# An attention and expert block on one core: GpSimd's modulation held back by one chunk's rows, the first step's keys loaded in two parts, the last values computed among the first scores

## The chip, the cores and the metric

The kernel runs on one core of one Trainium2 chip. The metric is the device time of one execution in microseconds. A core has five engines that run their own instruction streams and meet at semaphores: TensorE (PE, matrix products into PSUM), VectorE (DVE), ScalarE (ACT), GpSimd (POOL) and SyncE (SP), which here issues nearly all transfers between the core's memory (SBUF) and the chip's memory.

## The reference

One adaptive-layer-norm block on x of shape (2, 2048, 256): a conditioned layer norm, 16-head attention of head size 16 with its own layer norm and a residual, a second conditioned layer norm and a mixture of 8 experts, 2 chosen for each row, with three layers each. Cut to the part that the change touches:

```python
mod = (_silu(c) @ wmod).reshape(2, 6, 1, -1)
sa, ca, ga, sb, cb, gb = (mod[:, i] for i in range(6))
h = _layernorm(x) * (1 + ca) + sa
# attention, on h:
xn = _layernorm(h) * ln_gamma + ln_beta
qkv = einsum('bsh,oh->bso', xn, W_qkv) + b_qkv          # q, k, v of 16 heads of 16
probs = softmax(q @ k.T / sqrt(16))                     # 2 batches x 16 heads, 2048 x 2048
ctx = probs @ v
x = x + ga * (h + ctx @ W_out.T + b_out)
# then _layernorm(x) * (1 + cb) + sb, the gate, top 2 of 8 experts, x + gb * experts
```

## The kernel before

The rows go in four chunks of 512 positions for each of the two batches. The stage before attention, which I call the front, does this for each chunk c: the vector engine takes the first layer norm's statistics (`first_norm`), ScalarE centres the rows into `h_tile` (`first_centred`, line 998), GpSimd multiplies by 1 + ca and adds sa in place (`modulate`, lines 1609 and 1611, one instruction for a batch each; `pair(c)` does both batches of chunk c + 1), the vector engine normalises again (`second_norm`: statistics, a chain of small instructions of lines 1198 to 1208 with ScalarE's square root inside, then eight instructions of line 1212 that write `y_tile`, four for a batch). TensorE transposes the rows (`turn`, line 686), ScalarE takes them out of PSUM into `xn_t` (`transposed`), and TensorE projects: `queries_keys` (line 698) into PSUM banks 2 to 5, `values` (line 707) into banks 6 and 7. Queries and keys are kept as two parts, high and rest: ScalarE writes the high part (`heads`, line 1013), the vector engine the rest (`split`, line 1244), both into the SBUF buffer `parts[b]`, which holds one chunk of one batch. SP writes `parts` to memory (`store_parts`, four transfers of 512 KB for a chunk and batch). ScalarE waits at line 1018 until the last chunk's writes of that buffer are down. The vector engine adds the bias to the values (line 1249) into `vall`. Between chunk 3's two batches the vector engine computes the gates (lines 1315 to 1326).

Attention then takes heads in groups of four (8 groups over both batches) and queries in chunks of 512: 32 steps, each of 32 fills. A fill is one pair of matmuls (`scores`, line 756: 128 queries by 512 keys for two heads) whose row maxima the vector engine takes (`maximum`, line 1338); the pair of PSUM banks alternates, so `scores(i)` waits for the maximum of fill i - 2. The maxima of a step become a row that is loaded beside the queries (`load_m`), and a second product (`scores_t`, line 769) with the maxima subtracted goes through ScalarE's exponential (line 1076) to the product with the values (`pv`, line 791). Scores run `AHEAD` = 40 fills in front of the rest: those 40 stand alone at the start of attention. The queries q6 and keys k6 lie with their parts in 16-row strips, six loads for a step's queries (64 KB each, `load_q`) and six for a group's keys (256 KB each, `load_k`).

The order is written out by hand on each engine. On SP, the loads of the first step come after the writes of chunk 3's first queries and keys; the rest of chunk 3's writes are behind them. GpSimd begins with three memsets and is then free to modulate a chunk as soon as ScalarE has centred it.

```python
    act.wait_ge(parts_out[b], c * (16 * 4))                       # heads(c, b), line 1018
    pool.wait_ge(ln1_done, c * B + (b + 1))                       # modulate(c, b), line 1608
    t, kb, r = u // 8, u // 2 % 4, u % 2                          # scores, maximum: queries outermost
    pe.wait_ge(max_done, i - 1)                                   # scores(i), line 753
```

Of the kernel before, what the change touches and what calls it, by code (L numbers as in the profile page):

```python
# [26 lines left out]
HEADS, HD = 16, 16  # L27
# [19 lines left out]
AHEAD = FILLS + 8  # L47
LOADS = TERMS * PAIRS
# [36 lines left out]
def build(nc, x, cols, rows, wmod, wqkv_t, wout_t, gate_t, w1, w2, w3, b3, ident, tri_b, ones_b, token, out):  # L85
# [12 lines left out]
    with ctx:  # L98
# [202 lines left out]

        def bank_of(i, j):

            return ps[:, ST_AT + at_narrow[ST, 2 * i + j] % 3, :]
# [133 lines left out]
        def _(sp):  # L438
# [27 lines left out]
            with sp.Fori(0, CHUNKS - 1) as c:  # L466
                for b in range(B):
                    store_parts(c, b)

# [5 lines left out]
            def load_k(g):  # L475
                for term, part in enumerate((0, 1, 0)):
                    for j in range(2):
                        at = 64 * j + term * HD
                        sp.dma_start(k6[at:at + HD, g % 2, :, :].bitcast(f32), heads_of(k_parts[part], g, j)).then_inc(k_in[g % 2], 16)
# [79 lines left out]

            store_last(0, first_out)  # L560
            store_last(1, first_out)
            sp.wait_ge(parts_out[0], 16 * 4 * (CHUNKS - 1))
            sp.wait_ge(first_out, 16 * 2)
            sp.wait_ge(fixed_done, 1)
            load_k(0)
            load_q(0)
            load_q(1)
            load_q(2)
            store_last(2, parts_out[0])
            store_last(3, parts_out[0])  # L570
            store_parts(CHUNKS - 1, 1)
            sp.wait_ge(parts_out[0], 16 * (4 * CHUNKS - 2))
# [80 lines left out]
        def _(pe):  # L653
# [58 lines left out]
            def project(c, first, last):  # L712

                if not first:
                    turn(c, 1, first)
                queries_keys(c, 0, first)
                if first:
                    turn(c, 1, first)
                for u in range(2):
                    values(c, 0, u, first)  # L720
                queries_keys(c, 1, first)
                values(c, 1, 0, first)
                if not last:
                    turn(c + 1, 0, False)
                values(c, 1, 1, first)
# [18 lines left out]
            def scores(i):  # L744

                n, u = i // FILLS, i % FILLS
                t, kb, r = u // 8, u // 2 % 4, u % 2
                if u == 0:
                    pe.wait_ge(q_in[n % 3], (n // 3 + 1) * (LOADS * 16))
                    if n % CHUNKS == 0:  # L750
                        pe.wait_ge(k_in[n // CHUNKS % 2], (n // CHUNKS // 2 + 1) * (LOADS * 16))
# [410 lines left out]
        def _(dve):  # L1162
# [76 lines left out]

            def split(c, b):  # L1240
# [6 lines left out]
                for u in range(2):  # L1247
                    dve.wait_ge(v_mm, c * (2 * B) + (2 * b + u + 1))
                    v.tensor_tensor(
                        vall[:, b * HEADS:(b + 1) * HEADS, ds(c * TILES + 2 * u, 2), 0:HD].rearrange(  # L1250
                            "p h t d -> p t h d"),
                        ps[:, 6 + u, :].rearrange("p (t h d) -> p t h d", t=2, d=HD),
                        on_two(rs[:, R_BV:R_BV + H], 2).rearrange("p t (h d) -> p t h d", d=HD),
                        ALU.add).then_inc(v_ready, 1)
# [56 lines left out]
            split(CHUNKS - 1, 0)  # L1311
# [16 lines left out]
            base = count[0]  # L1328
            split(CHUNKS - 1, 1)


            def maximum(i):
                n, u = i // FILLS, i % FILLS
                t, kb, r = u // 8, u // 2 % 4, u % 2
                dve.wait_ge(scores_mm, i + 1)
                if u == 0 and n > 1:
                    dve.wait_ge(top_done, n - 1)
# [452 lines left out]
```

## Time and profile before

| what | us |
|---|---|
| median of three runs | 1864.64 (1862.07 to 1867.03) |
| the profiled execution, its own time | 1863.34 |
| its span, first to last instruction | 1861.5 |
| TensorE busy in the span | 1703.7 (92%) |
| VectorE busy | 1628.9 (88%) |
| ScalarE busy | 1356.0 (73%) |
| GpSimd busy | 464.5 (25%) |
| mean granted TensorE clock | 0.949 of full |

The profile's chain of waits, which is followed back from the last instruction, is 79% TensorE, 8% VectorE, 3% ScalarE and 3% transfers. Three stages matter: the front to 139 us, the 40 fills that stand alone from 148 to 195 us, and the steady part of attention from 195 to about 1520 us; the experts follow. In a timeline row the columns are the start, the time from the first to the last of a run of like instructions, the engine, the line, the operation, the tile written and the tiles read, the shape and the count; in brackets stands the idle time before and what ended it.

### The profile page before, as it was taken

What the parts mean: (1) busy time and instruction counts of PE and PEld (TensorE: products, weight loads), DVE (VectorE), ACT (ScalarE), POOL (GpSimd) and SP (SyncE); (2) the same over time, 40 slices, a digit from 0 to 9 for tenths busy, and PEclk for the clock granted to TensorE, in tenths of its full rate; (3) what the DMA queues carried; (4) which work ended last, traced back from release to release, by engine and by line L of the source; (5) the groups of instructions that cost most, each with busy time, mean ns of one, the idle gap of its engine ahead of it and who ended that gap; (6) DMA issues with size and microseconds to landing.
All of it is one profiled execution on the core that took longest, in us unless ns stands there. A gap on an engine that the chain in (4) does not pass through costs nothing.

```text
span 1861.5 us, 36360 instructions
## 1 busy us (share of the span) xinstructions
PE 1703.7 (92%) x14364; PEld 782.1 (42%) x14364; DVE 1628.9 (88%) x2093; ACT 1356.0 (73%) x2490; POOL 464.5 (25%) x544
## 2 busy tenths in 40 slices
PE   6795999999999999999999999999999954399995
PEld 3462333333333333333333333333333443398984
DVE  7878999999999999999999999999997366388883
ACT  4430688888888888888888888888888723256662
POOL 3401132222232222231100000100000047356666
PEclk9895899999999999999999999999999976699997
DMA  4477123342264343226413111400000033689994
GB/s 162 132 184 135 30 79 118 73 125 76 82 127 114 113 75 112 76 82 143 125 41 64 30 30 52 76 26 13 13 13 11 16 115 122 228 252 293 248 273 59
DMA packets 130487, 192.72 MB, mean 104 GB/s; under 512 B 21702, under 2 KB 98060, under 8 KB 125836
## 3 DMA queue, kind: packets, MB, share of 16 engines
q1 hardware_dynamic: 113708, 168.75, 32.5%
q0 software_dynamic: 16608, 21.64, 6.0%
q8 instruction: 113, 1.85, 0.4%
q14 instruction: 58, 0.48, 0.1%
HBM read 91.53 MB, written 93.81 MB: 100 GB/s over the span
## 4 chain that ended last, share of the span: by engine, by line
PE 79%; DVE 8%; ACT 3%; DMA 3%; POOL 2%; issue 2%; SPq 1%; POOLq 0%; DVEq 0%; ACTq 0%
PE ps L791 30%; PE ps L769 24%; PE ps L756 12%; PE ps L901 8%; DVE small L1338 2%; POOL out L1740 2%; PE ps L698 1%; DMA out<-xs,t 1%; ACT t L1076 1%; PE ps L921 1%; ACT t L1056 1%; PE ps L707 1%; POOL sorted_rows L1722 1%; DVE small L1189 1%; DMA q<-q_parts 1%
## 5 line engine op out<-in xcount | busy, mean ns | idle before, releaser
L1338 DVE TENSOR_REDUCE small<-ps 128x2 f32<-128x1024 f32 x1024 | 1247.5, 1225 | 41.2 <-PE ps L756 36.2
L1076 ACT ACTIVATE t<-ps 128x512 f32<-128x512 f32 x1024 | 555.4, 595 | 87.1 <-PE ps L769 70.6
L1076 ACT ACTIVATE prob<-ps 128x512 f32<-128x512 f32 x1024 | 556.4, 597 | 77.1 <-PE ps L769 60.4
L769 PE MATMUL ps<-q,k 50*128 50x512 f32 x2048 | 533.5, 498 | 2.5 <-DMA q<-mrows 2.4
L756 PE MATMUL ps<-k,q 48*128 48x512 f32 x2048 | 440.1, 411 | 22.0 <-DVE small L1338 13.1
L769 PEld LDWEIGHTS ps<-q,k 50*128 50x128 f32 x2048 | 209.3, 183 | 429.3 <-ACT t L1076 197.4
L791 PE MATMUL ps<-t,vall 128*17 128x256 f32 x4096 | 321.7, 386 | 8.5 <-ACT t L1056 8.3
L791 PE MATMUL ps<-prob,vall 128*17 128x256 f32 x4096 | 320.9, 385 | 0.4 <-ACT prob L1076 0.4
L756 PEld LDWEIGHTS ps<-k,q 48*128 48x128 f32 x2048 | 210.9, 191 | 41.6 <-DVE small L1338 31.5
L1644 POOL CAST mparts<-small 128x8 fp32r<-128x8 f32 x64 | 10.5, 193 | 730.6 <-DVE small L1345 730.6
L1740 POOL DMA_INDIRECT out<-xs,t x92 | 149.7, 1627 | 101.2 <-DVE xs L1566 40.3
L791 PEld LDWEIGHTS ps<-t,vall 128*17 128x17 f32 x4096 | 68.9, 95 | 196.4 <-ACT t L1076 101.5
L791 PEld LDWEIGHTS ps<-prob,vall 128*17 128x17 f32 x4096 | 68.0, 95 | 186.9 <-ACT t L1076 89.9
L1133 ACT ACTIVATE ht_h<-ps 128x512 fp32r<-128x512 f32 x46 | 25.0, 596 | 99.0 <-PE ps L921 99.0
L1679 POOL TENSOR_TENSOR call<-call,t 128x512 f32<-128x512 f32 x16 | 20.5, 1279 | 281.6 <-DMA t<-rec_rows 281.6
L1522 DVE TENSOR_TENSOR hid_l<-t,hid_h 128x512 fp32r<-128x512 f32 x92 | 63.7, 693 | 30.3 <-ACT t L1148 29.5
L901 PE MATMUL ps<-wx,hid_h 128*128 128x256 f32 x368 | 79.6, 287 | 2.1 <-DVE hid_l L1522 2.1
L1144 ACT ACTIVATE hid_h<-ps,wx 128x512 fp32r<-128x512 f32 x92 | 63.5, 690 | 21.7 <-PE ps L901 15.2
L1722 POOL DMA_INDIRECT sorted_rows<-hrow,idx x64 | 66.5, 1039 | 34.1 <-issue 18.3
L901 PEld LDWEIGHTS ps<-wx,hid_h 128*128 128x128 f32 x368 | 63.9, 192 | 3.3 <-DVE hid_l L1522 2.8
L698 PE MATMUL ps<-call,t 128*128 128x512 f32 x128 | 59.9, 624 | 4.7 <-ACT call L1006 4.7
L1148 ACT ACTIVATE t<-ps,wx 128x512 f32<-128x512 f32 x92 | 62.7, 681 | 0.0
(193 smaller groups left out, 1383.2 us busy)
## 6 DMA issues: line engine op xcount, KB each, us to landing
sorted_rows<-pad_row SPq DMA_DIRECT2D x72, 520.0 KB, 6.1
wx<-w_parts SPq DMA_DIRECT2D x23, 1538.0 KB
k<-k_parts SPq DMA_DIRECT2D x48, 256.0 KB, 9.4
q<-q_parts SPq DMA_DIRECT2D x192, 64.0 KB, 2.8
hs<-sorted_rows SPq DMA_DIRECT2D x23, 520.0 KB, 10.1
q_parts<-parts SPq DMA_DIRECT2D x16, 512.0 KB, 5.1
k_parts<-parts SPq DMA_DIRECT2D x16, 512.0 KB, 6.9
raw<-w SPq DMA_DIRECT2D x24, 256.0 KB
```

Of the source, the lines that this page charges most:

```text
L698: last = mm(ps[:, 2 + o, :], wqkv[:, k, o * P:(o + 1) * P], xn_t[:, b, k, :], start=(k == 0), stop=(k == KC - 1))
L756: last = mm(pair_of(i)[:, j, :], q6[h, n % 3, r, t * P:(t + 1) * P], k6[h, n // CHUNKS % 2, r, kb * CHUNK:(kb + 1) * CHUNK], start=True, s ...
L769: mm(bank_of(i, j), k6[h, n // CHUNKS % 2, r, k * P:(k + 1) * P], q6[h, n % 3, r, :], start=True, stop=True).then_inc(st_mm[j], 1)
L791: last = mm(ps[32 * j:32 * j + VW, ACC, c], vall[:, g * QUAD + j, k, :], prob[k % 2][:, j, c], start=(k == 0 and half == 0), stop=(k == ST ...
L901: last = mm(o, stationary[a](k), moving[m](k), start=(n == 0), stop=(n == 3 * KC - 1 and not more))
L1076: nc.scalar.activation(prob[k % 2][:, 2 * r + j, :], bank_of(i, j), ACT.Exp, scale=HD ** -0.5).then_inc(exp_done, 1)
L1144: nc.scalar.activation(hid_h[:, l, b, fo, :], bank, ACT.Relu, bias=bias)
L1148: nc.scalar.activation(h_full[:, j % 2, :], bank, ACT.Relu, bias=bias).then_inc(relu_out, 1)
L1338: v.tensor_reduce(mx[n % 2][:, t, r, :, kb], pair_of(i), AX.X, ALU.max).then_inc(max_done, 1)
L1522: v.tensor_tensor(hid_l[:, l, b, fo, :], h_full[:, j % 2, :], hid_h[:, l, b, fo, :].bitcast(f32), ALU.subtract).then_inc(low_out, 1)
L1722: g.indirect_dma_start(sorted_rows[:, :], bass.IndirectOffsetOnAxis(idx[:, k, c, j:j + 1], 0), hrow[:, c % 2, j, :], None).then_inc(rows_o ...
L1740: g.indirect_dma_start(out, bass.IndirectOffsetOnAxis(tokx[:, s % RING, t:t + 1], 0), ys[:, s % RING, t, :], None, compute_op=ALU.add).the ...
```

## The change

GpSimd's first memset waits until the vector engine has copied the condition (`cond_done`). `pair(c)` for c of 1 and 2 waits until the first batch of chunk c's normalised rows is written (`y_ready`). SP loads the first step's keys in two parts: three chunks of them, with that step's queries, once chunk 2 of batch 0 is in memory, and the last chunk of keys, with the queries of the next two steps, behind all writes of chunk 3. In step 0 the fills run over key chunks outermost, so that the fourth chunk of keys is wanted from fill 24 on. The values of chunk 3 leave `project` and are computed behind fills 2, 4, 6 and 8; their addition on the vector engine goes behind the maxima of the same fills. The gates come ahead of both splits of chunk 3. The wait for all splits of chunk 3 moves from the first fill to the second, which is the first that writes banks of the projections.

```diff
+VALUES_AT = (2, 4, 6, 8)
+        def score_of(i):
+            n, u = i // FILLS, i % FILLS
+            if n:
+                return n, u // 8, u // 2 % 4, u % 2
+            return n, u // 2 % 4, u // 8, u % 2
+
+        def keys_loaded(g, i):
+            more = 0 if g % 2 else (0 if i < FILLS - 8 else 1)
+            return (g // 2 + 1 + more) * (LOADS * 16)
...
-            with sp.Fori(0, CHUNKS - 1) as c:
+            with sp.Fori(0, CHUNKS - 2) as c:
                 for b in range(B):
                     store_parts(c, b)
+            store_parts(CHUNKS - 2, 0)
...
+            sp.wait_ge(parts_out[0], 16 * 4 * (CHUNKS - 1))
+            sp.wait_ge(fixed_done, 1)
+            load_k(0, slice(0, S - CHUNK))
+            load_q(0)
+            store_parts(CHUNKS - 2, 1)
             store_last(0, first_out)
             store_last(1, first_out)
-            sp.wait_ge(parts_out[0], 16 * 4 * (CHUNKS - 1))
-            sp.wait_ge(first_out, 16 * 2)
-            sp.wait_ge(fixed_done, 1)
-            load_k(0)
-            load_q(0)
-            load_q(1)
-            load_q(2)
             store_last(2, parts_out[0])
             store_last(3, parts_out[0])
             store_parts(CHUNKS - 1, 1)
+            sp.wait_ge(first_out, 16 * 2)
+            load_k(0, slice(S - CHUNK, S))
+            load_q(1)
+            load_q(2)
...
                 queries_keys(c, 1, first)
-                values(c, 1, 0, first)
                 if not last:
+                    values(c, 1, 0, first)
                     turn(c + 1, 0, False)
-                values(c, 1, 1, first)
+                    values(c, 1, 1, first)
...
-            for b in range(B):
-                pe.wait_ge(parts_ready[b], 4 * CHUNKS)
             for i in range(AHEAD):
+                if i == 1:
+                    for b in range(B):
+                        pe.wait_ge(parts_ready[b], 4 * CHUNKS)
                 scores(i)
+                if i in VALUES_AT:
+                    at = VALUES_AT.index(i)
+                    values(CHUNKS - 1, at // 2, at % 2, False)
...
             base += 6 * LN
-            split(CHUNKS - 1, 0)
...
             base = count[0]
+            split(CHUNKS - 1, 0)
             split(CHUNKS - 1, 1)
...
                 maximum(i)
+                if i in VALUES_AT:
+                    at = VALUES_AT.index(i)
+                    split_values(CHUNKS - 1, at // 2, at % 2)
...
+            pool.wait_ge(cond_done, KC)
             g.memset(vall[:, :, :, HD:VW], 1.0).then_inc(fills, 1)
...
             def pair(c):
+                if c:
+                    pool.wait_ge(y_ready, c * B + 1)
                 for b in range(B):
                     modulate(c + 1, b, c * B + (b + 1))
```

On SP, the stretch around the first step's loads before (L464 and L558 are the writes of `parts`, L479 the key loads, L486 the query loads; what an instruction waits for stands in brackets):

```order
L558 DMA q_parts<-parts 128x2x512 [waits parts_ready0]
L558 DMA k_parts<-parts 128x2x512 [waits parts_ready0]
L479 DMA k<-k_parts 16x2x2048 [waits fixed_done,first_out,parts_out0]
L479 DMA k<-k_parts 16x2x2048 x5
L486 DMA q<-q_parts 16x2x512 x18
```

and the same stretch now (L477 and L573 are the writes, L493 the keys, L501 the queries):

```order
L477 DMA k_parts<-parts 128x2x512 x2
L493 DMA k<-k_parts 16x2x1536 [waits fixed_done,parts_out0]
L493 DMA k<-k_parts 16x2x1536 x5
L501 DMA q<-q_parts 16x2x512 x6
L477 DMA q_parts<-parts 128x2x512 [waits parts_ready1]
L477 DMA q_parts<-parts 128x2x512
L477 DMA k_parts<-parts 128x2x512 x2
L573 DMA q_parts<-parts 128x2x512 [waits parts_ready0]
```

The first loads now wait for `parts_out0` alone and stand ahead of the writes of chunk 2's second batch (`parts_ready1`), which stood ahead of everything shown in the first piece.

On the vector engine, the end of the front before (L1325 and L1326 are the last gates, L1244 the split of chunk 3's second batch, L1249 its values, L1338 the maxima):

```order
L1325 TENSOR_TENSOR t<-mod,rs 128x256
L1326 TENSOR_TENSOR gah<-t,mod 128x256 [waits dve_step]
L1244 SCALAR_TENSOR_TENSOR parts<-ps,cs,parts 128x512 [waits part1_ready,gates_done]
L1244 SCALAR_TENSOR_TENSOR parts<-ps,cs,parts 128x512 [waits part1_ready] x3
L1249 TENSOR_TENSOR vall<-ps,rs 128x2x16x16 [waits v_mm] x2
L1338 TENSOR_REDUCE small<-ps 128x2 [waits scores_mm] x34
```

and now (L1350 and L1351 the gates, L1275 the splits, L1264 the values, L1363 the maxima):

```order
L1350 TENSOR_TENSOR t<-mod,rs 128x256
L1351 TENSOR_TENSOR gah<-t,mod 128x256 [waits dve_step]
L1275 SCALAR_TENSOR_TENSOR parts<-ps,cs,parts 128x512 [waits part1_ready,gates_done]
L1275 SCALAR_TENSOR_TENSOR parts<-ps,cs,parts 128x512 [waits part1_ready] x7
L1363 TENSOR_REDUCE small<-ps 128x2 [waits scores_mm] x3
L1264 TENSOR_TENSOR vall<-ps,rs 128x2x16x16 [waits v_mm]
L1363 TENSOR_REDUCE small<-ps 128x2 [waits scores_mm] x2
L1264 TENSOR_TENSOR vall<-ps,rs 128x2x16x16 [waits v_mm]
```

All eight splits of chunk 3 now stand behind the gates, and four additions of values stand between the first maxima.

## Rows read from the trace of the kernel before

**Rows 1.** Windows: busy us of PE, PEld, DVE, ACT, POOL, clock, transfers.

```profile
56.00:64.60 8.60, 0.00 (x0) 0.00 (x0) 8.15 (x11) 2.52 (x5) 6.99 (x3) 0.73 0.00 1
...
112.00:113.00 1.00, 1.00 (x3) 0.38 (x2) 1.00 (x4) 0.66 (x2) 0.00 (x0) 1.00 0.40 100
...
120.00:130.00 10.00, 10.00 (x33) 5.90 (x32) 4.79 (x10) 2.77 (x5) 0.00 (x0) 1.00 0.95 264
...
139.00:148.00 9.00, 0.18 (x1) 0.00 (x0) 1.90 (x4) 0.00 (x0) 0.00 (x0) 0.66 1.01 132
148.00:195.00 47.00, 32.39 (x85) 12.14 (x86) 45.47 (x41) 1.55 (x2) 13.04 (x12) 0.50 0.59 117
195.00:1520.00 1325.00, 1299.86 (x12368) 478.74 (x12365) 1241.46 (x1139) 1142.11 (x2129) 208.48 (x363) 0.99 0.27 71
```

**Rows 2.** Chain of waits, 120 to 200 us: start, duration, engine or transfer.

```profile
123.51 6.80 DMA k_parts<-parts
...
135.42 12.39 DMA q<-q_parts
...
148.89 38.55 DVE small L1338 x34
```

**Rows 3.** Timeline of the vector engine, second normalisation of chunk 1.

```profile
54.85 1.17 DVE L1198 TENSOR_SCALAR small<-small 128x8 f32<-128x8 f32 x1
...
56.53 1.91 DVE L1202 TENSOR_TENSOR small<-small 128x8 f32<-128x8 f32 x1
58.47 2.26 DVE L1204 TENSOR_TENSOR small<-small 128x8 f32<-128x8 f32 x1
60.77 0.17 DVE L1206 TENSOR_SCALAR small<-small 128x8 f32<-128x8 f32 x1
60.98 2.19 DVE L1208 TENSOR_TENSOR small<-small 128x8 f32<-128x8 f32 x1
```

**Rows 4.** Timeline of GpSimd in the same stretch, its first and last of four.

```profile
53.63 2.36 POOL L1609 TENSOR_TENSOR call<-call,mod 128x1024 f32<-128x1024 f32 x1 [4.18 <-ACT call L998]
...
60.79 2.35 POOL L1611 TENSOR_TENSOR call<-call,mod 128x1024 f32<-128x1024 f32 x1
```

**Rows 5.** Timeline of the vector engine, the rest of the front.

```profile
42.31 2.73 DVE L1244 SCALAR_TENSOR_TENSOR parts<-ps,cs,parts 128x512 fp32r<-128x512 f32 x4 [4.68 <-ACT parts L1013]
...
107.03 2.70 DVE L1189 BATCH_NORM_STATS2 small<-call 128x6 f32<-128x256 f32 x8
...
112.00 2.67 DVE L1212 TENSOR_SCALAR call<-call,small 128x256 f32<-128x256 f32 x8
...
129.58 0.49 DVE L1317 TENSOR_SCALAR mod<-mod 128x256 f32<-128x256 f32 x2
...
136.98 2.73 DVE L1244 SCALAR_TENSOR_TENSOR parts<-ps,cs,parts 128x512 fp32r<-128x512 f32 x4
139.62 1.28 DVE L1249 TENSOR_TENSOR vall<-ps,rs 128x512 f32<-128x512 f32 x2
```

**Rows 6.** Timelines of the vector engine and of GpSimd, the first 13 us.

```profile
5.79 3.44 DVE L1179 COPY t<-small 128x256 f32<-128x256 f32 x2
...
12.63 0.17 DVE L1198 TENSOR_SCALAR small<-small 128x8 f32<-128x8 f32 x1
...
5.38 3.51 POOL L1602 MEMSET k<- 32x4096 f32 x1
```

**Rows 7.** Timeline of TensorE, where chunks 1 and 2 begin.

```profile
64.64 1.97 PE L686 MATMUL ps<-idf,call 128*128 128x128 f32 x8 [8.69 <-DVE call L1212]
...
92.27 1.09 PE L686 MATMUL ps<-idf,call 128*128 128x128 f32 x8 [2.35 <-DVE call L1212]
93.20 1.89 PE L707 MATMUL ps<-t,call 128*128 128x256 f32 x8
...
95.89 7.03 PE L698 MATMUL ps<-call,t 128*128 128x512 f32 x16
```

**Rows 8.** Timeline of ScalarE: centring of chunk 2.

```profile
51.48 4.04 ACT L998 ACTIVATE call<-xs,small,rstd 128x256 f32<-128x256 f32 x8 [1.43 <-DVE small L1225]
```

More of the change, by code:

```diff
@@ L464, in store_parts, with load_k @@
                     sp.dma_start(dst.rearrange("r p s -> p r s"), parts[:, b, o].bitcast(f32)).then_inc(parts_out[b], 16)
-            with sp.Fori(0, CHUNKS - 1) as c:
+            with sp.Fori(0, CHUNKS - 2) as c:
                 for b in range(B):
                     store_parts(c, b)
+            store_parts(CHUNKS - 2, 0)
             def heads_of(a, g, j):
                 return a[g * (QUAD * HD):(g + 1) * (QUAD * HD), :].rearrange("(r j d) s -> j d r s", r=PAIRS, j=2)[j]
-            def load_k(g):
+            def load_k(g, keys=slice(0, S)):
                 for term, part in enumerate((0, 1, 0)):
@@ L478, in load_k @@
                         at = 64 * j + term * HD
-                        sp.dma_start(k6[at:at + HD, g % 2, :, :].bitcast(f32), heads_of(k_parts[part], g, j)).then_inc(k_in[g % 2], 16)
+                        sp.dma_start(k6[at:at + HD, g % 2, :, keys].bitcast(f32), heads_of(k_parts[part], g, j)[:, :, keys]
+                                     ).then_inc(k_in[g % 2], 16)
             def load_q(n):
@@ L718, in project @@
                     turn(c, 1, first)
-                for u in range(2):
-                    values(c, 0, u, first)
+                if not last:
+                    for u in range(2):
+                        values(c, 0, u, first)
                 queries_keys(c, 1, first)
-                values(c, 1, 0, first)
                 if not last:
+                    values(c, 1, 0, first)
                     turn(c + 1, 0, False)
-                values(c, 1, 1, first)
+                    values(c, 1, 1, first)
             turn(0, 0, True)
@@ L744, in scores @@
             def scores(i):
-                n, u = i // FILLS, i % FILLS
-                t, kb, r = u // 8, u // 2 % 4, u % 2
-                if u == 0:
+                n, t, kb, r = score_of(i)
+                if i % FILLS == 0:
                     pe.wait_ge(q_in[n % 3], (n // 3 + 1) * (LOADS * 16))
-                    if n % CHUNKS == 0:
-                        pe.wait_ge(k_in[n // CHUNKS % 2], (n // CHUNKS // 2 + 1) * (LOADS * 16))
+                if i % FILLS == 0 and n % CHUNKS == 0 or i == FILLS - 8:
+                    pe.wait_ge(k_in[n // CHUNKS % 2], keys_loaded(n // CHUNKS, i))
                 if i >= 2:
@@ L1238, in second_norm, with split_values @@
                     last.then_inc(y_ready, 1)
+            def split_values(c, b, u):
+                dve.wait_ge(v_mm, c * (2 * B) + (2 * b + u + 1))
+                v.tensor_tensor(
+                    vall[:, b * HEADS:(b + 1) * HEADS, ds(c * TILES + 2 * u, 2), 0:HD].rearrange(
+                        "p h t d -> p t h d"),
+                    ps[:, 6 + u, :].rearrange("p (t h d) -> p t h d", t=2, d=HD),
+                    on_two(rs[:, R_BV:R_BV + H], 2).rearrange("p t (h d) -> p t h d", d=HD),
+                    ALU.add).then_inc(v_ready, 1)
             def split(c, b):
@@ L1246, in split @@
                                            ALU.subtract).then_inc(parts_ready[b], 1)
[L1247 to L1254, printed above, removed]
+                if c < CHUNKS - 1:
+                    for u in range(2):
+                        split_values(c, b, u)
             dve.wait_ge(x_in[0], 16 * B)
@@ L1328, in _ @@
             base = count[0]
+            split(CHUNKS - 1, 0)
             split(CHUNKS - 1, 1)
             def maximum(i):
-                n, u = i // FILLS, i % FILLS
-                t, kb, r = u // 8, u // 2 % 4, u % 2
+                n, t, kb, r = score_of(i)
                 dve.wait_ge(scores_mm, i + 1)
-                if u == 0 and n > 1:
+                if i % FILLS == 0 and n > 1:
                     dve.wait_ge(top_done, n - 1)
```

## The prediction

> **What bounds the kernel now.** I read the busy time by stage first, then the chain of waits from 120 to 200 us, then the timelines of each engine before 150 us. From 195 to 1520 us TensorE is busy nearly all the time [rows 1]; nothing in that stage is changed, so I look for the effect before it. The chain there reads backwards like this [rows 2]. The vector engine takes the row maxima of the first 40 fills (a fill is one pair of score matrices, line 756) one after another, 34 of them in 38.55 us, 1.134 each; nothing later can start before them. The first begins at 148.89, once the queries q have landed at 135.42 + 12.39 = 147.81; their loads stood behind the store of the last keys, down at 123.51 + 6.80 = 130.31. So until 148 the end is set by a round trip through memory, and TensorE, whose projections end at 139.2, sits idle [rows 1].
>
> Ahead of the round trip is the front: four chunks of normalise, transpose, project, split. Its clearest waste is at 54.85 to 63.14 [rows 3]: four instructions on 8 numbers each, of lines 1198, 1202, 1204 and 1208, take 1.17, 1.91, 2.26 and 2.19 us where the one of line 1206, which falls between two GpSimd instructions, takes 0.17. Each long one ends within 0.04 us of the end of a GpSimd instruction (53.63 + 2.36 = 55.99 against 56.02; 60.79 + 2.35 = 63.14 against 63.17) [rows 3, 4]. They are held until GpSimd lets go. TensorE waits 8.69 us for their result and then runs at half clock (1.2 instead of 2.4 GHz) [rows 1, 7].
>
> **The change part by part.** I call y(c) the normalised rows of chunk c, QK the query and key projections of a batch, store(c, b) the four writes of them to memory. All times are of the profiled execution: span 1861.5, its own time 1863.34 (1.84 lie around the span, and stay), which is 1.3 under the median of the runs shown, 1864.64.
>
> *The memsets at the start wait for the condition.* The copies of line 1179 end at 9.23 only because a memset holds them until 8.89 [rows 6]; free of it they would end near 4. But the three memsets (two of 3.51, one of about 1, 8.1 with their gaps) then run from 4.1 to 12.3 and can hold the next instruction of that kind (line 1198, ending at 12.8 now [rows 6]) until there. Gain 0.45; bounds 0 and 1.4, the latter if it slips between two memsets and line 1206 alone is held. I take 0.45.
>
> *GpSimd's second and third pair wait for y of the chunk before.* In the second normalisation the excess is 1.00 + 1.74 + 2.09 + 2.02 = 6.85; ScalarE is busy with line 998 until 51.48 + 4.04 = 55.5 [rows 8], so its root comes 0.5 earlier and not 1.0: gain 6.4, and TensorE's transposes start at 58.3 instead of 64.64. TensorE then has waited 2.3 us and not 8.7. A wait of 2.35 us left it at full clock (92.27: eight transposes in 1.09; at 64.64 the same eight took 1.97) [rows 7], so transposes, values and transposes take 3.8 as at 92.27 to 95.89, not 6.2: gain 8.8 at QK of chunk 1, now at 62.1. Two QK of 6.9 and three value blocks of 1.75 (1.89 and 7.03 with the tail) follow without a gap, to 81.0. There y(2) must be ready. GpSimd's pair now runs from 58.2 to 67.8 (9.5 us, as before), late for nothing: the next normalisation starts when the first batch's values of chunk 1 are added, 62.1 + 6.9 + 3.5 + 0.7 = 73.2, and undisturbed it needs 6.4 to its first finished batch (107.03 to 112.00, and half of 2.67) [rows 5]: 79.6, before TensorE's 81.0. The 2.35 of waiting at 92.27 goes too: 92.27 - 81.0 = 11.3 in all. What is late next is TensorE itself; 1.4 us is the margin. Bounds: 6.4 (the dense stretch gives the rest back) and 11.3; I take 11.3, since each piece has its row. From here on all moves by 11.3.
>
> *Loads of the first step in two parts.* The writes of chunk 2, batch 0, were down by about 112.9, when their traffic ends [rows 1]; 11.3 earlier is 101.6. SP issues the keys of three chunks and q of one step at once: 1.18 + 0.39 MB. The old loads took from 130.31 to 147.81 for 1.57 + 0.39 MB, 112 GB/s [rows 2]: now 14.0 us, landed at 115.6. That is before TensorE is free: its projections ended at 139.2 [rows 1]; less 11.3, less four value blocks of about 1.75 that move behind, plus 1.2: 122.1. The 1.2 is because the gates (7.4 us, 129.58 to 136.98) [rows 5] now precede the split of chunk 3 on the vector engine. So the round trip leaves the chain. But store(2, 1), queued behind these loads on SP, is what ScalarE waits for before it may overwrite the second batch's buffer (line 1018). 2.1 MB at the 264 GB/s of the stores from 120 to 130 [rows 1], 7.9 us, behind 115.6: 123.5. Then one ScalarE copy, taken as long as a split, 0.7, and four splits, 2.7 [rows 5]: 126.9, and only then the second fill and the first maximum may start. Gain 148.89 - 126.9 = 22.0. Bounds: 25.3 if the store overtakes the loads (the last split is then set by TensorE: 122.1 + 1.5), 18.0 if it runs at two thirds of its pace.
>
> The last keys and q of the next steps stand behind the stores of chunk 3 on SP: some 4.2 MB of stores from 123.5 (16 us), then 0.39 MB each (3.5 us): last keys at 143, q at 147. They are needed at fill 24 (126.9 + 23 x 1.134 + 2.6 = 155.6) and fill 32 (164.7): hidden, with 12 us of cover; past that, each microsecond costs one.
>
> *The last values among the first scores.* Four splits of 0.64 enter the row of maxima: 2.6 us [rows 5] at least. TensorE's block of eight matmuls takes 1.75 at full clock [rows 7], so about 3.5 at half. At full clock it fits beside the maxima. At half, two fills take 0.8 + 0.8 + 3.5 = 5.1 where two maxima take 2.27 (0.8: 32.39 us busy for some 41 fills at half clock [rows 1]): 2.8 lost for each block, 11.2 for four. TensorE waits from 122.5 to 126.9 around the first fill, 4.4 us, between the 2.35 that left the clock at full and the 8.69 that did not [rows 1, 7]. I take one block slow and three fast: 2.8 + 3 x 0.64 = 4.7; bounds 2.6 and 11.2.
>
> *The sum.* 1863.34 - 0.45 - 22.0 + 4.7 = 1845.6; the 11.3 is inside the 22.0. I predict 1845.6.
>
> **The rivals.** *The freed rows are held again* (chance 8%). GpSimd now starts as the first batch of y is done, and four instructions of line 1212 for the second batch are still to come. If GpSimd holds them as it holds line 1198, three of the four wait out 2.36 each: 6.1 more each time (3 x 2.36 less their own 1.0). So y(2) is at 79.6 + 6.1 against 81.0, 4.7 late, and its second batch, normally 1.3 behind and wanted 2.8 behind, another 4.6: 9.3 of the 11.3. Time 1855. For it: line 1198 is the same operation. Against it: 256 elements take 0.33 in line 1212 and under 0.25 in line 1317, so line 1212 runs at the single rate, and the single-stream line 1244 at 42.31 is as long beside GpSimd (2.73 for four) as alone [rows 5].
> The Trainium skill (SBUF — State Buffer, Who interferes with whom) says that a tensor_scalar from SBUF to SBUF can take a two-port mode and is then blocked for the whole GpSimd instruction, which read for line 1212 is this rival; it adds that two SBUF inputs are held by a GpSimd instruction that reads SBUF, and with that, on lines 1202, 1204 and 1208, the trace agrees (1.91 to 2.26 us).
>
> *Half clock through all four value blocks* (12%): 11.2 instead of 4.7, 1852. For it: the scores of now run at half clock from 148 to 195 [rows 1]. Against it: with the blocks TensorE has no gaps, and after the wait before 64.64 it was back at full clock by 92.27 [rows 7].
>
> *The held instructions are not GpSimd's doing* (5%): the front gains nothing, store(2, 0) is down at 112.9, loads at 126.9, store(2, 1) at 134.8, the first maximum at 138.2: 10.7 - 4.7 + 0.45, so 1857. Against it stand the common ends above.
>
> *Slower: the loads hold store(2, 1) back* (5%). The second batch of chunk 3 now waits for a store behind 1.57 MB of loads to 16 rows; before, it did not. At 40 GB/s they would land at 140.9, the store at 148.8, the first maximum at 152.2: 3.3 later than now, plus 4.7, less 0.45: 1871. It decides from a landing of store(2, 1) at about 141 on, where the 22.0 is down to 4.3; the loads run at 112 GB/s above, and the traffic from 139 to 148 at 132 [rows 1], so it needs a third of that.
>
> **How the numbers follow.** The forecast has 70%, with a range of its own of 1840 to 1850 (25.3 and 2.6 at one end, 18.0 and 4.7 at the other). The range of 8 in 10 takes in the first three rivals, and the bounds at the fast end (1.4, 25.3 and 2.6 would be 1839): 1838 to 1857. A change under 0.3%, 5.6 us, cannot be told from none here. Faster by more: the forecast, the first two rivals and most of the third, 92%. Within: part of the third and of the last, 4%. Slower: 4%.
>
> **What would show it.** Right: the small instructions of the second normalisation at 0.17 us and TensorE's wait at 55.9 about 2.3 long; first transposes of y(2) near 80.5 without a wait; the first maximum near 126.4, released by the splits and not by a load; ScalarE's last group of line 1013 waiting for a write to memory; maxima 3 to 9 spread by 3 to 7 us; the stage behind as long as now, 1325. Wrong: TensorE waiting for q or keys at fill 0 or 24, lines 1198 to 1212 still longer than 0.4 us, a first maximum after 130, or a stage behind 195 that has changed its length.

## The result, and the profile after

The changed kernel takes 1855.84 us (median of five runs, 1853.54 to 1856.76) where the kernel before took 1865.0 beside it: a ratio of 0.9955, with a 95% interval of 0.9942 to 0.9968. On a second chip it was 0.9967 (0.9956 to 0.9979). So it is faster, by about half a per cent, but the forecast was 1845.6: of the 17.7 us forecast for the profiled execution (1863.34 to 1845.6), 7.5 came (the profiled execution after takes 1855.84, its span 1854.0).

The page's busy times (us, share of the span, instructions) answer to the table of before:

```profile
PE 1706.0 (92%) x14364; PEld 783.7 (42%) x14364; DVE 1624.7 (88%) x2093; ACT 1355.5 (73%) x2490; POOL 463.1 (25%) x544
```

No engine has more than 5 us less or more to do than before; what moved is when they wait. The timeline of the vector engine after, at the second normalisation of chunks 1, 2 and 3 (line 1233 is the former line 1212; columns as before):

```profile
54.49 0.17 DVE L1219 TENSOR_SCALAR small<-small 128x8 f32<-128x8 f32 x1
...
55.53 0.17 DVE L1223 TENSOR_TENSOR small<-small 128x8 f32<-128x8 f32 x1
...
56.14 0.17 DVE L1229 TENSOR_TENSOR small<-small 128x8 f32<-128x8 f32 x1
56.34 8.83 DVE L1233 TENSOR_SCALAR call<-call,small 128x256 f32<-128x256 f32 x8
...
83.94 8.83 DVE L1233 TENSOR_SCALAR call<-call,small 128x256 f32<-128x256 f32 x8
...
111.51 2.67 DVE L1233 TENSOR_SCALAR call<-call,small 128x256 f32<-128x256 f32 x8
```

The four instructions that took 1.17 to 2.26 us [rows 3] take 0.17, as forecast. The eight that follow now take 8.83 us in chunks 1 and 2. In chunk 3, where GpSimd is idle, they take 2.67, as they did before [rows 5]. GpSimd's timeline and TensorE's at chunk 1 show why, and who pays:

```profile
57.80 2.46 POOL L1638 TENSOR_TENSOR call<-call,mod 128x1024 f32<-128x1024 f32 x1 [8.72 <-DVE call L1233]
60.34 2.34 POOL L1640 TENSOR_TENSOR call<-call,mod 128x1024 f32<-128x1024 f32 x1
62.63 2.39 POOL L1638 TENSOR_TENSOR call<-call,mod 128x1024 f32<-128x1024 f32 x1
```

```profile
57.78 1.18 PE L703 MATMUL ps<-idf,call 128*128 128x128 f32 x8 [2.22 <-DVE call L1233]
58.74 3.54 PE L724 MATMUL ps<-t,call 128*128 128x256 f32 x8
65.22 1.76 PE L703 MATMUL ps<-idf,call 128*128 128x128 f32 x8 [2.94 <-DVE call L1233]
66.78 8.09 PE L715 MATMUL ps<-call,t 128*128 128x512 f32 x16
...
117.88 7.03 PE L715 MATMUL ps<-call,t 128*128 128x512 f32 x16
...
187.75 0.80 PE L786 MATMUL ps<-q,k 50*128 50x512 f32 x2 [1.43 <-DMA q<-mrows]
```

The last two had stood here before:

```profile
118.38 7.03 PE L698 MATMUL ps<-call,t 128*128 128x512 f32 x16
...
194.35 0.79 PE L769 MATMUL ps<-q,k 50*128 50x512 f32 x2 [1.40 <-DMA q<-mrows]
```

The first batch's four instructions are done at 56.34 + 4 x 0.334 = 57.68, GpSimd starts at 57.80, and the eighth ends at 56.34 + 8.83 = 65.17, just behind the end of GpSimd's third instruction (62.63 + 2.39 = 65.02). That is the time of one held instruction of line 1233 for each of GpSimd's first three. TensorE's first wait is 2.22 us, as forecast (2.3), but the block of values behind it takes 3.54, where the forecast had 1.89, its full-clock row [rows 7]. Then TensorE waits a second time, 2.94 us, for the second batch's rows, and comes back at half clock: eight transposes in 1.76 and the sixteen projections, slow at first, in 8.09, where 1.09 and 7.03 are the full-clock rows [rows 7]. Chunk 2 repeats it. Chunk 3's first projections start at 117.88, against 118.38 before: of the 11.3 us forecast for the front, 0.5 came, and 0.35 of that stands already before chunk 1 (the splits at 42.31 before [rows 5] start at 41.96 now) and belongs to the memsets.

The chain of waits after, over the rest of the front and the first fills (start, duration, engine or transfer):

```profile
83.94 8.85 DVE call L1233 x8
...
105.84 7.12 DMA k_parts<-parts
...
120.04 13.84 DMA k_parts<-parts
133.90 0.70 ACT parts L1034
134.62 2.73 DVE parts L1275 x4
137.35 1.14 DVE small L1363
...
152.53 28.28 DVE small L1363 x25
```

From 105.84 on it runs as the forecast said: the writes of chunk 2's second batch land behind the loads at 133.88, then one copy of ScalarE, four splits, and the first maximum, no longer behind a load of q [rows 2]. By the vector engine's timeline it starts at 137.26 (as are the times of the first maximum below), 11.6 earlier than the 148.89 of before, where 22.0 was forecast. TensorE's transposed scores, the first work behind the 40 fills, start at 187.75 against 194.35: 6.6 earlier, so 5.0 of the 11.6 went back among the first maxima, where 4.7 was forecast. The stretch of 1325 us behind that is as busy as before:

```profile
187.00:1512.00 1325.00, 1299.42 (x12364) 478.06 (x12365) 1240.23 (x1139) 1140.65 (x2127) 207.16 (x363) 0.99 0.27 71
```

TensorE's 1299.42 stands beside 1299.86 [rows 1]. The loss lies in the front.

### The profile page after: what moved, and what is told of

Same layout as the page of the kernel before. It is cut to its first block, busy times and chain, and to the rows that moved or that the text cites. A ratio compares the mean times of both kernels' runs of the same rounds, so it can differ in the third digit from the quotient of the medians.

```text
span 1854.0 us, 36354 instructions
## 1 busy us (share of the span) xinstructions
PE 1706.0 (92%) x14364; PEld 783.7 (42%) x14364; DVE 1624.7 (88%) x2093; ACT 1355.5 (73%) x2490; POOL 463.1 (25%) x544
## 4 chain that ended last, share of the span: by engine, by line
PE 79%; DVE 8%; DMA 3%; ACT 3%; issue 2%; POOL 2%; SPq 1%; POOLq 0%; DVEq 0%; ACTq 0%
PE ps L808 30%; PE ps L786 24%; PE ps L773 12%; PE ps L922 8%; DVE small L1363 2%; POOL out L1772 2%; DMA out<-xs,t 1%; ACT t L1097 1%; DMA k_parts<-parts 1%; DVE call L1233 1%; PE ps L942 1%; ACT t L1077 1%; PE ps L715 1%; POOL sorted_rows L1754 1%; PE ps L877 1%
## 5 line engine op out<-in xcount | busy, mean ns | idle before, releaser
L1363 DVE TENSOR_REDUCE small<-ps 128x2 f32<-128x1024 f32 x1024 | 1247.8, 1225 | 33.8 <-PE ps L773 28.9
L1544 DVE TENSOR_TENSOR ht_l<-ps,ht_h 128x512 fp32r<-128x512 f32 x46 | 29.6, 686 | 37.8 <-ACT ht_h L1154 37.7
```

The source lines that it names most:

```text
L1363: v.tensor_reduce(mx[n % 2][:, t, r, :, kb], pair_of(i), AX.X, ALU.max).then_inc(max_done, 1)
L1544: v.tensor_tensor(ht_l[:, b, k, :], ps[:, 2 * b + k, 0:SLOT], ht_h[:, b, k, :].bitcast(f32), ALU.subtract).then_inc(ht_low, 1)
```

## The experiments

Theory A: GpSimd holds the second batch's four instructions of line 1233, and that alone eats the front's gain; the other steps of the forecast hold. Its rivals were that the front is bound elsewhere (B), that line 1233 is slow for another reason (C), and, for the rest of the change, that the values among the scores are free or cost what the trace shows. Four runs went together on one chip, four on a second, and four on a third. The kernel before had a median of 1866.42, 1862.86 and 1862.22 on them, so ratios are compared across chips and microseconds within one.

**The pair waits for both batches.** The change with one number altered:

```diff
-                    pool.wait_ge(y_ready, c * B + 1)
+                    pool.wait_ge(y_ready, c * B + B)
```

> The changed kernel with one number altered: GpSimd's pair waits for both batches of the normalised rows of the chunk, not for the first alone. Theory A (GpSimd holds the four instructions of line 1233 that write the second batch, and this eats the front's gain): the groups of eight of line 1233 take 2.67 us again where they took 8.83, TensorE's projections of chunk 1 follow its transposes with a gap of about a microsecond and not 2.94, chunk 2 starts near 81 instead of 86.8, chunk 3's first projections near 107 instead of 117.9, the first writes of chunk 2 are down near 102, the first maximum is near 126.4 instead of 137.3, and the time is 1845 to 1847. Rival B (the front is bound elsewhere, and a pair that starts 1.3 us later still becomes the next wait): line 1233 is short again, but chunk 3 starts where it does now and the time stays at 1855 to 1857. Rival C (line 1233 is slow for another reason, such as TensorE's or ScalarE's traffic beside it): it still takes 8.8 us, and the time is 1856.

Measured: 1850.14 us, ratio 0.9921 (0.9907 to 0.9934). Its timelines of the vector engine and of TensorE:

```profile
56.32 2.67 DVE L1233 TENSOR_SCALAR call<-call,small 128x256 f32<-128x256 f32 x8
...
127.65 3.48 DVE L1363 TENSOR_REDUCE small<-ps 128x2 f32<-128x1024 f32 x3
```

```profile
57.75 1.26 PE L703 MATMUL ps<-idf,call 128*128 128x128 f32 x8 [2.27 <-DVE call L1233]
58.81 3.45 PE L724 MATMUL ps<-t,call 128*128 128x256 f32 x8
...
62.97 7.03 PE L715 MATMUL ps<-call,t 128*128 128x512 f32 x16
...
81.88 1.04 PE L703 MATMUL ps<-idf,call 128*128 128x128 f32 x8
...
107.93 7.03 PE L715 MATMUL ps<-call,t 128*128 128x512 f32 x16
...
127.88 0.80 PE L773 MATMUL ps<-k,q 48*128 48x512 f32 x2 [3.99 <-DVE parts L1275]
```

Line 1233 is back at 2.67, and TensorE has no wait from 57.75 on until chunk 3's split. Chunk 3's first projections are 10.45 us earlier than before (118.38 - 107.93), 0.35 of it by the memsets, and the first maximum stands at 127.65 against a forecast of 126.4. B and C fall. What is missing from the 11.3 goes with TensorE's clock: behind a wait of 2.27 us eight matmuls of values took 3.45, where I had taken 1.89 from the row behind a wait of 2.35 [rows 7]. In a later profile of the same front at full clock (the first of the two in the last section) these projections start at 106.28, 12.1 earlier than before. The profiled execution's own time is 1849.17, 3.6 over the forecast of 1845.6 and over the 1845 to 1847 expected here: 1.2 of it is the first maximum, and the rest lies behind it. What follows the start of the transposed scores lasts 1669.5 us here and 1668.8 to 1670.4 in the other three profiles of this chip, against 1667.2 and 1666.3 in the traces of before and after, whatever the front did. Why is open: in the runs below it lasts 1666.0 to 1671.6 us, and two profiles on one chip whose transposed scores start within 0.01 us of each other (174.84 and 174.85) differ there by 1.5.

**The kernel before with that wait alone**, for both batches:

```diff
             def pair(c):
+                if c:
+                    pool.wait_ge(y_ready, c * B + B)
```

> The kernel before with the pair's wait alone, for both batches; loads, values and memsets as before. Theory A: the front alone gains about 11 us, the loads are down at about 136.5 instead of 147.8, the first maximum is near 137.6, and the time is about 1852 (11.3 under the kernel before). Rival B (the front is bound elsewhere): no gain, 1863 to 1865.

Measured: 1855.76, ratio 0.9948 (0.9934 to 0.9961), 10.7 us by the medians, and the first maximum at 139.72 where 148.89 was. The first maximum is 9.2 earlier where 11.3 was expected: TensorE's first wait is 3.87 us here and not 2.3, the eight matmuls of values behind it take 3.18, and chunk 3's first projections start 9.5 earlier (108.87). So the old order of loads and values passes nearly all of the front's gain on, and this one wait is worth as much as the whole change.

**The kernel before with the wait as the change has it**, for the first batch:

```diff
             def pair(c):
+                if c:
+                    pool.wait_ge(y_ready, c * B + 1)
```

> The kernel before with the pair's wait alone, for the first batch as the change has it. Theory A: chunk 1's short chain is free, the second batch is held instead, and what is left is the 0.5 us that the front of the changed kernel gained: 1862 to 1864, no difference that can be measured. Rival (the wait as written does bring the gain, and the new order of the loads gives it back): about 1852.

Measured: 1865.37 against 1866.42, ratio 0.9989 (0.998 to 0.9998): within the 0.3% that cannot be told from none. Line 1212 shows the hold again, in both chunks:

```profile
56.68 8.82 DVE L1212 TENSOR_SCALAR call<-call,small 128x256 f32<-128x256 f32 x8
...
85.04 8.84 DVE L1212 TENSOR_SCALAR call<-call,small 128x256 f32<-128x256 f32 x8
```

**The changed kernel without the wait:**

```diff
-                if c:
-                    pool.wait_ge(y_ready, c * B + 1)
```

> The changed kernel without the pair's wait; the other parts stay. Theory A: the wait as written moves the end by 0.5 us, so the time is 1856 to 1857, and the 9.2 us gained come from the loads in two parts (about 13.5 at the first maximum) less the values among the scores (about 5). The small instructions of lines 1219 to 1229 take 1.2 to 2.3 us again and those of line 1233 2.67 for eight. Rival (the wait carries most of the 9.2): 1862 or more.

Measured: 1858.08, ratio 0.9957 (0.9943 to 0.997), the same as the change itself. The first maximum stands at 137.42 where the change has 137.26; that is 11.5 earlier than before, where 13.5 was expected. The long small instructions are back, and the eight rows are free:

```profile
58.13 2.26 DVE L1225 TENSOR_TENSOR small<-small 128x8 f32<-128x8 f32 x1
...
62.85 2.67 DVE L1233 TENSOR_SCALAR call<-call,small 128x256 f32<-128x256 f32 x8
```

These two runs and the change say one thing: the wait for the first batch moves the hold from the chain to the rows, and its worth is nil with the new order and with the old one. Chunk 3's first projections start at 117.73 without it and at 117.88 with it in the new order, at 118.38 and 119.03 in the old.

**The change once more**, on the second chip, to stand beside the runs that follow.

> The changed kernel as it is, once more, on the chip of the runs below, so that its distance from the waiting for both batches is read on one chip. Where the kernel before takes 1866.4, the ratio 0.9955 gives 1858, and theory A (the first maximum of the version that waits for both batches is 9.6 us earlier, 127.65 against 137.26) asks that it stands 8 to 10 us above that version's 1850.1. If it stands only 5 to 6 above, part of the 9.6 us is given back after the first maxima.

Measured: 1856.68, ratio 0.9967 (0.9956 to 0.9979). The both-batches version ran on another chip, so the distance from it is told by ratios alone: 0.9967 or 0.9955 against 0.9921, 6 to 9 us of some 1865.

**The values of chunk 3 back in the projections**, the wait as in the change:

```diff
-VALUES_AT = (2, 4, 6, 8)
+VALUES_AT = ()
...
-                if not last:
-                    for u in range(2):
-                        values(c, 0, u, first)
+                for u in range(2):
+                    values(c, 0, u, first)
...
-                if c < CHUNKS - 1:
-                    for u in range(2):
-                        split_values(c, b, u)
+                for u in range(2):
+                    split_values(c, b, u)
```

> The changed kernel with the values of chunk 3 computed in the projections again, as before the change; the pair's wait stays at the first batch. If the values among the first scores cost the 5.0 us that the trace after shows between the first maximum and the end of the 40 fills, while in the projections they delay TensorE's first fill from 137.5 to about 139 and the first maximum from 137.3 to about 140.2: about 2 us faster than the changed kernel, 1855 to 1856 where that takes 1858. Rival (they hide beside the maxima, as the change has it): 2 to 3 us slower, 1860 to 1861.

Measured: 1852.96, ratio 0.9948 (0.9932 to 0.9965), 3.7 us under the change on the same chip (about 2 was expected). The first maximum moves from 137.35 to 139.73, 2.4 later, but no addition and no block of TensorE stands among the maxima, and the transposed scores start at 185.20 instead of 187.78. The 3.7 us alone are under the 0.3% (5.6 us) that cannot be told from none; with the 2.6 us of the traces beside them, and the next run, they say that moving the values cost time.

**Both edits**: the wait for both batches, and the values in the projections.

> Both edits: the pair waits for both batches, and the values of chunk 3 stay in the projections. If the values among the scores cost 4.8 us and delay nothing else, the first maximum comes at about 130.2 instead of 127.65 and the time is about 2 us under the 1850.1 of the version with the wait alone: 1848. Rival (they are free among the maxima): 1852 to 1853.

Measured: 1843.04, ratio 0.989 (0.9872 to 0.9907): 13.6 us under the change on the same chip, where about 10 was expected. On the third chip the same kernel ran once more:

> The version with the wait for both batches and all values of chunk 3 in the projections once more, on the chip of the run above: ratio 0.989 to the kernel before by the run before this one.

Measured: 1841.87, ratio 0.9883 (0.9862 to 0.9904). The chain of waits in this second profile:

```profile
108.11 6.87 PE ps L715 x16
114.98 3.45 PE ps L724 x16
118.44 6.87 PE ps L715 x16
125.30 3.47 PE ps L724 x16
...
128.79 0.69 DVE vall L1263
129.48 15.84 DVE small L1361 x14
```

By TensorE's timeline chunk 3's first projections start as in the version with the wait alone (107.95 against 107.93), and it works on without a gap to 128.8; the first maximum comes at 129.40. The four blocks of values, 7.0 us, put it back by only 1.75, because they stand where TensorE had waited 1.39 us for chunk 3's splits and 3.99 at the second fill. Among the maxima the same four cost 4.8: the transposed scores start at 174.85 here and at 177.92 there.

**The first chunk of keys alone ahead of the writes**, with the wait for both batches and the values among the scores:

The lines on SP are these; TensorE's waits for the keys follow them and are not shown:

```diff
-            load_k(0, slice(0, S - CHUNK))
+            load_k(0, slice(0, CHUNK), k_first)
             load_q(0)
             store_parts(CHUNKS - 2, 1)
+            load_k(0, slice(CHUNK, S - CHUNK))
```

> The pair waits for both batches, and SP loads the first step's keys in three parts: the first chunk of keys with the queries, then the writes of chunk 2's second batch, then chunks two and three, and the fourth as in the change. If the writes queued behind 1.57 MB of loads hold the first maximum (the writes land at 124.3 and TensorE waits 4.0 us for the splits), they land near 118, TensorE's wait shrinks to about 1.5 us, the first maximum is near 125.5 instead of 127.65, the first block of values runs at full clock and not in 3.73 us, and the time is 3 to 4 us under 1850.1: 1846 to 1847. Rival (those writes are not what ends last, or the second part of the keys is late at fill 8): 1850 or more, with TensorE waiting for k at the ninth fill.

Measured: 1842.79, ratio 0.9885 (0.9866 to 0.9905). Timelines of ScalarE and TensorE:

```profile
119.88 1.27 ACT L1038 ACTIVATE parts<-ps,cs 128x512 fp32r<-128x512 f32 x2 [4.27 <-DMA k_parts<-parts]
```

```profile
125.04 0.49 PE L777 MATMUL ps<-k,q 48*128 48x512 f32 x2 [1.23 <-DVE parts L1279]
126.08 0.80 PE L777 MATMUL ps<-k,q 48*128 48x512 f32 x2 [0.55 <-DVE small L1367]
126.81 3.27 PE L726 MATMUL ps<-t,call 128*128 128x256 f32 x8
```

ScalarE's wait for the writes ends at 119.88 instead of 124.29, TensorE's wait shrinks from 3.99 to 1.23, and the first maximum comes at 124.81 instead of 127.65: the writes queued behind 1.57 MB of loads were what held it, as the forecast had it. Two things missed. The ratio was below the 0.9921 by 6 to 7 us, more than the 3 to 4 expected; the transposed scores start 3.3 earlier (174.58 against 177.92), and the rest lies behind them or between the two chips, which no run separates. And the first block of values was mostly at half clock again (3.27), though TensorE had waited only 1.23 and 0.55 us before it.

**That order, with only two blocks of values among the scores:**

```diff
-VALUES_AT = (2, 4, 6, 8)
+VALUES_AT = (2, 4)
...
-                    values(CHUNKS - 1, at // 2, at % 2, False)
+                    values(CHUNKS - 1, 1, at, False)
```

> The version with the first chunk of keys alone ahead of the writes, and of chunk 3's four blocks of values only the second batch's two among the scores (behind fills 2 and 4); the first batch's two go back into the projections, where TensorE waited 1.4 us for a split. If the values cost only what they add to the row of maxima, and TensorE alone ends the front: projections end at 123.5, first maximum near 125, two additions of 0.6 and up to 1.8 us for a first block at half clock: 40th maximum 1 to 2 us ahead of the version with all values in the projections and the second-batch wait, and the time 1 to 2 us under that one's ratio of 0.989 to the kernel before, about 0.988. Rival (the block at half clock eats it): the same as that one, 0.989 to 0.990.

Measured: 1841.67, ratio 0.9882 (0.9862 to 0.9903), against 1841.87 for the version with all values in the projections on the same chip. The rival came: the two cannot be told apart, and their transposed scores start within 0.01 us of each other (174.84 and 174.85): the first maximum is 2.8 earlier (126.58, where 125 was expected), and the two blocks among the scores, the first of them 2.85 us long, give 2.8 back. The simplest of these versions, one number and the values where they were, is as good as any, some 20 us under the kernel before.

**Line 1233 in halves.** Each instruction cut into two of 128 elements; the rest is the change.

```diff
-                        last = centred(y_tile[:, b, t, :], h_tile[c % 2][:, b, t, :], b, t)
+                        for w in (slice(0, H // 2), slice(H // 2, H)):
+                            last = centred(y_tile[:, b, t, w], h_tile[c % 2][:, b, t, w], b, t)
```

> The changed kernel with each instruction of line 1233 cut into two of 128 elements, to see what its 0.33 us is made of. If it is time per element (the reading on which the prediction rested), the sixteen halves of chunk 3, with GpSimd idle, take about 2.7 us together, as the eight whole ones; if most of it is a fixed cost for each instruction, 4.0 to 4.5 us. Beside GpSimd's pair, in chunks 1 and 2, the second batch now has eight instructions for four GpSimd instructions to hold: if each is held until the GpSimd instruction beside it ends, the group ends with the pair, in 11 us or more where the eight took 8.83.

One execution was timed, at 1865.76 us. Measured in its trace, in chunk 1 beside GpSimd and in chunk 3 without it:

```profile
56.31 12.72 DVE L1233 TENSOR_SCALAR call<-call,small 128x128 f32<-128x128 f32 x16
...
120.24 4.19 DVE L1233 TENSOR_SCALAR call<-call,small 128x128 f32<-128x128 f32 x16
```

Sixteen halves take 4.19 us where eight wholes took 2.67. One whole is 0.334, one half 0.262, so 128 elements cost 0.072 and, on a straight line through these two sizes, each instruction has 0.19 besides. The elements of line 1233, the former 1212, run at 0.56 ns each; the 0.33 that I read as a slow rate is mostly a fixed part. The Trainium skill (VectorE: DVE Perf Modes, The TRN2 errata — SBUF-src ops pay a fixed extra latency per instruction) says that vector instructions that read SBUF run slower than specified by a fixed cost for each instruction and not by a factor; a fixed part of 0.19 us in this pair of rows fits that. Beside GpSimd the group now outlasts all four of its instructions (69.03 against 68.18).

**A memset beside line 1233.** The both-batches version, with one memset of 3.51 us moved from the start to chunk 1, behind the first batch's rows (the lines that it leaves at the start, and the counts of its semaphores, are not shown):

```diff
+                if c == 1:
+                    pool.wait_ge(y_ready, c * B + 1)
+                    g.memset(k6[32:64, 0, :, :].bitcast(f32), 1.0).then_inc(fixed_done, 1)
+                    pool.wait_ge(fixed_done, 2)
```

> The version with the wait for both batches, with the memset of the keys' strip at rows 32 to 64 (3.51 us, writes only) moved from the start to chunk 1, behind the first batch's normalised rows, so that it stands beside the second batch's four instructions of line 1233. If any GpSimd instruction on this memory holds line 1233, the eight take 5 to 6 us in chunk 1 and 2.67 in chunks 2 and 3; if only an instruction that also reads does, 2.67 in all three. In the first 13 us the small instruction of line 1219 is no longer held to the end of a second 3.51 us memset and takes 0.17.

One execution was timed, at 1851.18 us. Measured in its trace, in the vector engine's timeline (start, chunk 1, chunk 2) and in GpSimd's:

```profile
11.78 0.17 DVE L1219 TENSOR_SCALAR small<-small 128x8 f32<-128x8 f32 x1
...
55.82 5.94 DVE L1233 TENSOR_SCALAR call<-call,small 128x256 f32<-128x256 f32 x8
...
81.14 2.67 DVE L1233 TENSOR_SCALAR call<-call,small 128x256 f32<-128x256 f32 x8
```

```profile
57.26 3.71 POOL L1643 MEMSET k<- 32x4096 f32 x1 [8.69 <-DVE call L1233]
```

GpSimd's memset ran from 57.26 for 3.71 us, to 60.97; the eight took 3.3 us more than alone, and a GpSimd instruction that only writes is enough for that. The start shows the same with the sign turned: without the second long memset the small instruction of line 1219 takes 0.17, where the change has 0.57.

## Why the prediction was wrong

**The step that failed** is the cost of GpSimd's new wait. The first rival, the freed rows held again, had its mechanism, its place and its price (1855), and I gave it 8%. I set it aside on two rows, and neither carried it. "256 elements take 0.33 in line 1212 and under 0.25 in line 1317, so line 1212 runs at the single rate": a duration of one size does not separate a rate from a fixed part, and in halves 0.19 of the 0.33 comes out as fixed. The other row, line 1244 as long beside GpSimd as alone, is a different operation: I called it single-stream, but it reads two, `ps` and `parts`, one of them from PSUM. What was like for like, line 1198 held for 1.17 us [rows 3], stood on the rival's side: lines 1198 and 1212 are both tensor_scalar from SBUF to SBUF. The Trainium skill (SBUF — State Buffer, Who interferes with whom) says that such an instruction can take a mode with two ports, and is then blocked for the whole of a GpSimd instruction that came first; the trace agrees with it for line 1233, 8.83 us against 2.67.

So the term was nothing and not 11.3 (the 0.5 of the front is the memsets' 0.35 and a rest too small to read), even less than the 2.0 that the rival left, since TensorE also lost its clock twice (8.09 and 7.84 for projections that take 7.03). That the time came within 1 us of the rival's 1855 is in part luck: the first maximum came 1.5 us later than the rival's sum has it (135.7), and what follows the start of the transposed scores was 0.9 shorter than before.

**The memsets.** Forecast 0.45 from line 1198, held till about 12.3. Line 1219 was held to 12.45 (11.88 + 0.57), and the normalisation ends 0.35 earlier. Right.

**The loads in two parts.** The order of events was right: the splits release the first maximum, and they wait for the writes that are queued behind the loads. From the landing of the first writes to the first maximum the forecast had 25.3 us (101.6 to 126.9); the both-batches version took 24.6 (103.02 to 127.65), the change 24.3 (112.96 to 137.26). The 22.0 held the 11.3 of the front; without it 11.6 came, 0.35 of that from the memsets, and the version without the wait has its first maximum at the same place (137.42).

**The values among the scores.** Forecast 4.7, one block slow and three fast: 5.0 in the change, 4.8 with the both-batches wait, and the first block alone at half clock (3.78 us against 1.99 for each of the others). The term was right. What I did not ask is whether the move was worth it: I took four blocks off TensorE's front, where it waited for the splits anyway, so that with a fast front they cost 1.75 in their old place and not 7.

**The third rival** (the front gains nothing) had the first maximum at 138.2 and the time at 1857, near what came, but by another cause: the held instructions were GpSimd's doing, as the version that waits for both batches shows. Neither of the other two rivals came: three of four blocks ran at full clock, and the writes behind the loads landed at 133.88, well ahead of 141. (The "third" of the pace in that last rival belongs to its price of 1871; a landing at 141 already takes 1.57 MB in 31.5 us, 50 GB/s, under half of the 112.)

## What to carry to other kernels

When a wait is to keep two engines out of each other's way, list every instruction of the first engine that is still to come when the wait ends, and ask of each whether it is of the kind that was held; a wait one signal too early only moves the hold. A duration at one size says nothing about a rate: take a second size of the same operation before a rival is dismissed on it. Work moved out of a stage is worth something only if that engine, and not a wait, ends the stage; here, with the fast front, the values cost 1.75 us where they were, in what had been idle time, and 4.8 where they went.

## What the runs showed of the hardware

A memset of GpSimd, which reads nothing, held line 1233 (5.94 against 2.67 us) as its multiplications and additions of two inputs did. An instruction of line 1233, a tensor_scalar on 128 x 256 fp32 elements with two scalars from SBUF, has about 0.19 us of fixed cost in its 0.33, by the two sizes timed. TensorE's clock behind a short wait is not settled by the length of the wait. One kernel, both batches waited for and the values in the projections, had this in its two profiles, on the second and on the third chip:

```profile
57.70 1.09 PE L703 MATMUL ps<-idf,call 128*128 128x128 f32 x8 [2.19 <-DVE call L1232]
58.63 1.89 PE L724 MATMUL ps<-t,call 128*128 128x256 f32 x8
```

```profile
57.77 1.09 PE L703 MATMUL ps<-idf,call 128*128 128x128 f32 x8 [2.18 <-DVE call L1232]
58.70 3.15 PE L724 MATMUL ps<-t,call 128*128 128x256 f32 x8
61.65 1.50 PE L703 MATMUL ps<-idf,call 128*128 128x128 f32 x8
```

The wait and the first transposes are equal to 0.01 us, and the next block is at full clock in the one and mostly at half in the other, which costs the rest of the front 1.6 us. The step of the prediction that read "a wait of 2.35 us left it at full clock" from a single row had an uncertainty of that size which I did not give it.
